# Twenty items beside the column groups and ten beside the row groups, in place of fifteen and fifteen

**Trace summary.** The page is one execution under the profiler, slowest core; times in us unless marked ns, Lnnn a source line. Parts: engine busy times, 40 slices in busy tenths (PEclk is TensorE's granted clock), DMA queues, the critical chain, the costliest instruction groups (busy, mean ns, idle before and its releaser), DMA issues.

```text
span 4428.3 us, 97049 instructions
## 1 busy us (share of the span) xinstructions
PE 3545.5 (80%) x33624; PEld 2431.6 (55%) x33624; DVE 2586.0 (58%) x3802; ACT 1875.7 (42%) x3852; POOL 1246.6 (28%) x1075
## 2 busy tenths in 40 slices
PE   3987978778887887878977798878988778884865
PEld 1544755456564564645655466554755456563755
DVE  6546764477554774538745576455765477554643
ACT  1545634165241752427532474325634165242621
POOL 0000341404413044220433214240241404413333
PEclk9998799888898798997999879889799888996665
DMA  7958688986989779996899968899689986999399
GB/s 273 297 187 276 209 275 263 326 279 197 312 259 315 255 200 307 289 315 224 240 303 310 302 206 257 273 325 292 208 272 268 330 280 194 316 261 286 96 288 287
DMA packets 824051, 1179.35 MB, mean 266 GB/s; under 512 B 56560, under 2 KB 574192, under 8 KB 823536
## 3 DMA queue, kind: packets, MB, share of 16 engines
q1 hardware_dynamic: 509136, 831.94, 61.5%
q10 hardware_dynamic: 314400, 340.86, 24.0%
HBM read 832.83 MB, written 339.74 MB: 265 GB/s over the span
## 4 chain that ended last, share of the span: by engine, by line
issue 33%; DMA 26%; PE 21%; POOL 10%; DVE 4%; SPq 3%; ACT 2%; ACTq 1%; POOLq 0%; DVEq 0%
DMA xr<-x 23%; POOL acc L496 4%; PE banks L1033 4%; PE banks L1034 4%; PE banks L1035 4%; POOL prob_col L486 4%; PE banks L1107 3%; PE banks L1109 2%; PE banks L1108 2%; DMA v_in<-v_pixel_major 2%; POOL qk_pair L468 2%; SPq L377 1%; DVE floor L770 1%; PE banks L1085 1%; DMA x_first<-x 1%
## 5 line engine op out<-in xcount | busy, mean ns | idle before, releaser
L1033 PE MATMUL banks<-wv_hi,x_hi 128*128 128x512 f16 x2304 | 936.2, 406 | 247.9 <-DVE x_lo L804 247.8
L812 DVE SCALAR_TENSOR_TENSOR v_out<-banks,proj,v_out 128x512 f16<-128x512 f32 x576 | 431.2, 749 | 1076.7 <-ACT v_out L591 1075.8
L496 POOL TENSOR_TENSOR acc<-acc,xr 128x768 f32<-128x768 f32 x384 | 716.3, 1866 | 878.0 <-DMA xr<-x 700.5
L1034 PE MATMUL banks<-wv_lo,x_hi 128*128 128x512 f16 x2304 | 930.1, 404 | 0.0
L1035 PE MATMUL banks<-wv_hi,x_lo 128*128 128x512 f16 x2304 | 924.5, 401 | 0.0
L591 ACT ACTIVATE v_out<-banks,proj 128x512 f16<-128x512 f32 x576 | 390.8, 684 | 970.3 <-PE banks L1035 968.9
L468 POOL TENSOR_TENSOR qk_pair<-qk_f,qk_pair 128x256 f16<-128x256 f32 x288 | 202.6, 703 | 2034.4 <-ACT qk_pair L607 2027.2
L1107 PE MATMUL banks<-prob_row,v_in 96*128 96x96 f16 x3072 | 475.0, 217 | 309.9 <-DMA v_in<-v_pixel_major 259.9
L893 DVE SCALAR_TENSOR_TENSOR acc<-banks,att,acc 128x384 f32<-128x384 f32 x768 | 443.1, 609 | 266.6 <-PE banks L1109 265.9
L1033 PEld LDWEIGHTS banks<-wv_hi,x_hi 128*128 128x128 f16 x2304 | 237.6, 103 | 519.7 <-issue 314.7
L1107 PEld LDWEIGHTS banks<-prob_row,v_in 96*128 96x128 f16 x3072 | 318.8, 104 | 367.0 <-issue 229.6
(11 more groups left out here) (104 smaller groups left out, 7055.4 us busy)
## 6 DMA issues: line engine op xcount, KB each, us to landing
v_in<-v_pixel_major SPq DMA_DIRECT2D x768, 384.0 KB, 7.1
x_raw<-x ACTq DMA_DIRECT2D x290, 512.0 KB, 6.9
x_next<-x SPq DMA_DIRECT2D x384, 384.0 KB, 3.7
v_pixel_major<-v_out ACTq DMA_DIRECT2D x576, 256.0 KB, 4.0
xr<-x SPq DMA_DIRECT2D x384, 384.0 KB, 9.5
out<-acc SPq DMA_DIRECT2D x384, 384.0 KB, 8.6
qk_halves<-qk_pair ACTq DMA_DIRECT2D x288, 128.0 KB, 4.1
x_first<-x SPq DMA_DIRECT2D x24, 768.0 KB, 9.0
```

Of the source, the lines that this page charges most:

```text
L496: nc.gpsimd.tensor_tensor(acc[tt][:, px], acc[tt][:, px], xr[n % XR][:, :], ALU.add).then_inc(res_added, 1)
L812: nc.vector.scalar_tensor_tensor(out=v_out[tile % V_OUT][:, :, 1, :], in0=bank[tile % 2][:, :].rearrange("p (t c) -> p t c", t=CT), scalar ...
L1033: nc.tensor.matmul(dst, s_hi, m_hi, start=(t == 0), stop=False)
L1034: nc.tensor.matmul(dst, s_hi, m_lo, start=False, stop=False)
```

**Timings so far.**

- time, median of 3 runs: 4426.95 us (4395.76 to 4439.74)
- profiled execution: time, span: 4430.1 us, 4428.3 us
- TensorE busy: 3545.5 us (80%)
- VectorE, ScalarE, GpSimd busy: 2586.0, 1875.7, 1246.6 us
- HBM: 265 GB/s over the span

**Computes.**

```python
q = einsum('bchw,oc->bohw', x, Wq) + bq      # 64 channels; k likewise
v = einsum('bchw,oc->bohw', x, Wv) + bv      # 512 channels
eH = einsum('bchw,bcpw->bhwp', q, k)         # along the column, the diagonal masked
eW = einsum('bchw,bchp->bhwp', q, k)         # along the row
att = softmax(concatenate([eH, eW], axis=3), axis=3)
outH = einsum('bcpw,bhwp->bchw', v, att[..., :H])
outW = einsum('bchp,bhwp->bchw', v, att[..., H:])
return gamma * (outH + outW) + x
```

**Modification.** The last loop takes 20 items beside the 48 column groups of a tile pair, and 10 beside its 48 row groups. The turn keeps its 10, and the number and order of items and groups are the same; only how they interleave on every engine differs (2.4 groups after an item beside columns, 4.8 beside rows, where it was 3.2 in both).

```diff
--- before.py
+++ after.py
@@ -73,8 +73,8 @@
     TURN = 10
     S_ITEMS = HEAD + NP + STATS
     T_ITEMS = ITEMS - S_ITEMS
-    DEAL = (T_ITEMS - TURN) // 2
-    assert T_ITEMS == 2 * DEAL + TURN
+    COL_DEAL, ROW_DEAL = 20, 10
+    assert T_ITEMS == 2 * (COL_DEAL + ROW_DEAL) + TURN
     RES_LAG = 2
     STORE_LAG = 6
     PROLOGUE_LAG = 4
@@ -311,10 +311,16 @@
         def groups_after(k, items):
             if not items:
                 return range(k, k + 1)
-            if k < DEAL:
-                return range(k * HALF // DEAL, (k + 1) * HALF // DEAL)
-            k -= DEAL + TURN
-            return range(HALF + k * HALF // DEAL, HALF + (k + 1) * HALF // DEAL) if k >= 0 else range(0)
+            turn = COL_DEAL + ROW_DEAL
+            if turn <= k < turn + TURN:
+                return range(0)
+            first = 0 if k < turn else HALF
+            k -= 0 if k < turn else turn + TURN
+            if k < COL_DEAL:
+                return range(first + k * (HALF // 2) // COL_DEAL, first + (k + 1) * (HALF // 2) // COL_DEAL)
+            k -= COL_DEAL
+            first += HALF // 2
+            return range(first + k * (HALF // 2) // ROW_DEAL, first + (k + 1) * (HALF // 2) // ROW_DEAL)
 
         block = ctx.enter_context(nc.Block())
```

**Estimate beforehand.** TensorE was taken to bound the columns and saturated DMA transfers the rows: net +2.7 us per pair, 5.4 per batch, 38 over seven batches, 4427 + 38 = 4465, shaded to 4460 us, range 4400 to 4505.

**Effect.** The kernel now needs 0.8% more time.

The changed kernel takes 4452.02 us (median of 6 runs, 4448.9 to 4464.77) where the one before takes 4422.76 (6 runs, 4395.76 to 4439.74): ratio 1.008, 95% interval 1.0043 to 1.0118. The profiled execution spans 4448.8 us, 20.5 us more than before.

A forecast was written before the change was run, and what follows sets the result against it.

The forecast's parts named there:

- TensorE limits the columns: Beside the columns TensorE was read as busy 66.16 of 75 us and 62.00 of 65 us.
- The forecast of +8.5 us for each pair: Columns: five items cost TensorE 10.7 us, 1 to 3 us of slack is used, so columns grow about 8.5 us.
- priced each item at 2.13 us: TensorE cost of an item: 12 matmuls, from 106 in 18.84 us in a stretch of items alone.
- The transfers limit the rows: Beside the rows the DMA engines are saturated, share 1.03 and 1.01, at 322 and 328 GB/s.
- TensorE's freed time in the rows is mostly time it would wait anyway: Rows: TensorE idles 18 and 30 us there, so removing items' matmuls mostly frees time it would wait.
- 18 and 30 us of idle TensorE: TensorE's idle time read beside the first and second pair's rows, stretches taken as 95 us each.
- Five items are worth 5.8 us to the rows of either pair: Rows: five items move about 1.9 MB; at 325 GB/s each pair's rows lose 5.8 us.
- The strongest way to the other side: Rows bound by latencies, not bytes, shorten 12 us each: -49 us, 4378 us; faster by over 1% given 0.17.

The follow-up runs named there:

- the other execution: New deal (20 beside columns, 10 beside rows) in the second tile pair alone, first keeping 15 and 15, against the kernel before: 4443.12 us, ratio 1.006.

**Why the total came out as predicted and its two halves did not.**

The prediction was 4460 us, 33 over before; measured are 4452.02, 29 over by the medians and 35 by the ratio. Columns and rows below are the stretches beside the 48 column groups and the 48 row groups of a tile pair, and their lengths are means over the seven batches of one profiled execution of each kernel. The forecast had two terms for each pair: five items lengthen the columns by 8.5 us, and shorten the rows by 5.8.

**The main cause.** Five items per tile pair leave a stretch that the transfers limit and enter one that TensorE limits. With the new deal in the second tile pair alone the kernel took 1.006 of the time before (1.0039 to 1.0081), with it in the first pair alone 1.0028 (1.0009 to 1.0046). In the second pair the columns grow by 4.9 us per batch to 67.0 us, with TensorE busy for all of it (66.8 us), and the rows give back only 0.7 us; seven batches make that 29 us. In the first pair +10.3 us and -11.1 us nearly cancel in the traces of the two kernels. That pair's balance is less sure than the second's: with the new deal there alone the kernel took 11 us more, and its rows with the old deal took 87.8 us in one execution and 84.5 in another.

**TensorE limits the columns: held.** With the x loads issued beside the columns cut to a quarter (which leaves three of their four channel tiles stale), so that the DMA share there fell from 0.73 to 0.62 and from 0.92 to 0.78, columns of 88.0 and 67.0 us stayed at 88.6 and 66.8. The forecast of +8.5 us for each pair was mis-sized: +10.3 and +4.9, 7.6 on the average. It priced each item at 2.13 us, but the twelve products of a v item start 0.22 us apart and those of a q/k item 0.11 us (columns of the second pair, granted clock 1.00), so 2.6 and 1.3 us. The traces show four v and one q/k item more between the marks of the first pair's columns, and about three and two in the second's. That is some 1.3 us of the 5.4 us between the pairs (an estimate); TensorE's busy time in the columns grew by 13.9 and 8.2 us, and the rest of that difference is not worked out. In the second pair 3.3 us of TensorE's 3.5 us of idle time were filled, and its granted clock rose from 0.987 to 1.0.

**The transfers limit the rows: held, more clearly in the first pair.** In the kernel before, with only the x loads beside the rows cut in the same way (2.3 and 1.5 MB less by the rates) and all of TensorE's work left, the rows fell from 87.8 to 80.5 us (from 84.5, if the other execution is taken for before) and from 81.1 to 78.4, and the kernel to 0.9847 of its time. At the rates of before, 320 and 337 GB/s, those bytes take 7.3 and 4.5 us (an estimate), so the second pair gave back less than its bytes. The loads that were cut go out through ScalarE's queue, and v_in, residual and stores, which the rows wait for, through SyncE's: taking traffic off one queue sped up the other. In the first pair's rows the median time from issue to landing fell from 10.7 to 9.3 us for a residual chunk and from 11.2 to 9.8 us for v_in. The Trainium skill, "DMA: Bandwidth & Descriptors", under "Rules for kernel authors", says that transfers issued from SP and ACT run on the same 16 DMA engines and interleave; these landings agree with it.

**TensorE's freed time in the rows is mostly time it would wait anyway: held in the main.** With matmuls worth some 10.3 us put back into each rows stretch of the changed kernel, without transfers, the rows grew by 1.8 and 2.4 us, about a fifth of the work. The forecast read 18 and 30 us of idle TensorE in the two rows stretches; the 30 came from a window that ran 15.4 us past the second pair's rows, where TensorE was idle for 19.6 us of 81.1 on the average. Had TensorE's work set the rows, those of the first pair would have returned from 76.7 towards 88 us. Whether the items' work on ScalarE and VectorE had a share in the 11.1 us was not tested by itself.

**Five items are worth 5.8 us to the rows of either pair: failed as a step.** The mean is right, (11.1 + 0.7) / 2 = 5.9 us, and neither pair is near it; the forecast gives no reason for one pair to make up for the other, so that the total came out is in part luck. The step took both pairs as alike, at 1.9 MB and 325 GB/s. Part of the asymmetry is which items move. By the program the first pair's five hold two x loads, three v stores and one q/k store (2.0 MB), and the second's one x load, three v stores and two q/k stores (1.6 MB). ScalarE's queue in fact carried 2.0 MB less beside the first pair's rows and 1.1 MB less beside the second's. Another part is what else the stretch moved. In the first pair the longer columns took up 0.4 MB more of SyncE's traffic, one more load of v_in (25 where 24 were issued before), and the rows had 2.6 MB less in all, at a rate that rose from 320 to 332 GB/s. In the second the columns issued one v_in load fewer (24 where it was 25), and SyncE's queue carried 0.4 MB more beside the rows, which had 0.7 MB less in all, while the rate fell from 337 to 331 GB/s. These rates are bytes over length, so they describe the lengths and do not explain them. In the second pair's rows a residual chunk landed sooner than before, too (8.8 us where it was 9.8), while TensorE's waits for v_in grew from 18.7 to 21.2 us per batch.

Three other reasons for the second pair's rows were ruled out in whole or in part, or found no support. A floor: with three x loads of the changed kernel's rows cut, the rows fell on to 76.9 us. Transfers put off in the columns: with the x loads there cut, the rows stayed at 81.0; the one v_in load that had moved into them stayed there, so for that load the reason is not excluded (1.2 us at 331 GB/s, an estimate). The granted clock, down from 0.90 to 0.80: with matmuls added it rose to 0.88 and the rows took 82.9 us, though this run can't exclude a small clock cost hidden under the added work. Why the rate falls in this pair and rises in the other stays open, as does the loss of 11 us with the new deal in the first pair alone, whose own two stretches took 165.6 us where 165.5 were before.

**The strongest way to the other side** was that the rows would shorten by 12 us each, as a loop of latencies. One pair's rows did shorten by 11.1, the other's by 0.7; with the transfers alone cut the first pair's gave 7.3 us, so bytes made a good part of it, and the times from issue to landing fell with them.

**What to carry to other kernels.**

Work that fills gaps should stand in the stretch where the resource that it needs is idle; moving it from a transfer-bound stretch to a TensorE-bound one swaps its transfer time there for its matmul time here, and in this kernel the second was the larger. Cost each stretch by itself: two that look alike in the program gave 11.1 and 0.7 us. Count what the moved items really issue (loads and stores in a fixed rhythm do not divide evenly), and test the two limits separately, once with the matmuls kept and the loads cut, once the other way round. Look at a stretch whose program is unchanged in several executions first: here one took 87.8 and 84.5 us.

**What the runs showed of the hardware.**

In the second pair's rows TensorE's granted clock fell from a mean of 0.90 to 0.80 when five items left, and rose to 0.88 when matmuls were put back: work removed from a stretch where TensorE waits slows the work that stays, between its levels of 1.2 and 2.4 GHz (128x512 products 0.43 and 0.22 us apart). The Trainium skill, "TensorE: Matmul & The Clock Gate", under "Part 1: The HAM clock gate", calls the throttled state the default and says that activity releases it; these rows agree in direction.

In that stretch the DMA engines moved 27.3 MB in 81.1 us before and 26.6 MB in 80.5 us after, both at a share of 1.05: the rate of full DMA engines is not a constant of the kernel, and ranged from 320 to 337 GB/s over the rows stretches of the two kernels.
